# Two attention layers in a fused tower: the weighing products with values as the stationary operand

**Profile.** How to read it: one execution, slowest core, us unless ns; L and a number is a source line. 1 busy time by engine, 2 the same in 40 slices (tenths; PEclk the granted TensorE clock), 3 DMA queues, 4 the chain that set the end, 5 groups by cost and what they waited for, 6 DMA issues and landing times.

```text
span 2913.2 us, 46723 instructions
## 1 busy us (share of the span) xinstructions
PE 2528.7 (87%) x16898; PEld 2002.2 (69%) x16898; DVE 1080.5 (37%) x2299; ACT 1188.3 (41%) x3645; POOL 392.0 (13%) x486
## 2 busy tenths in 40 slices
PE   5676889898898989998898989898988989898988
PEld 4564666767676776767676767767676767777766
DVE  7962334343233424243333334243333333243221
ACT  3231444534344353534344343535344343534433
POOL 0000020212102020212002020202111020212020
PEclk8776989888889898978888888988788887888876
DMA  5652122111120302111121202121121202111100
GB/s 165 151 136 57 34 58 48 37 45 41 34 51 20 69 16 44 40 45 37 34 51 35 54 16 51 34 48 37 30 54 35 51 16 44 37 44 37 30 4 4
DMA packets 349051, 136.68 MB, mean 47 GB/s; under 512 B 294020, under 2 KB 335876, under 8 KB 348740
## 3 DMA queue, kind: packets, MB, share of 16 engines
q1 hardware_dynamic: 347524, 129.11, 18.0%
q10 hardware_dynamic: 1280, 4.20, 0.6%
HBM read 70.37 MB, written 64.23 MB: 46 GB/s over the span
## 4 chain that ended last, share of the span: by engine, by line
issue 64%; PE 18%; POOL 10%; DMA 2%; ACT 2%; DVE 1%; SPq 1%; POOLq 0%; DVEq 0%; ACTq 0%
PE bank L873 8%; POOL rg L1862 3%; POOL rstd L1831 2%; PE bank L744 2%; PE bank L821 2%; PE bank L1104 1%; POOL qk_pad L1884 1%; PE bank L799 1%; PE bank L833 1%; PE bank L962 1%; PE bank L996 1%; ACT arena L1309 1%; PE bank L1011 1%; POOL arena L1824 1%; PE bank L1099 1%
## 5 line engine op out<-in xcount | busy, mean ns | idle before, releaser
L1677 DVE TENSOR_REDUCE negmax<-bank 128x2 f32<-128x512 f32 x512 | 343.4, 687 | 685.1 <-PE bank L962 440.7
L744 PE MATMUL bank<-ident,arena 128*128 128x128 f32 x2342 | 414.4, 306 | 123.7 <-ACT arena L1315 33.5
L873 PE MATMUL bank<-arena 128*128 128x64 f32 (+2 forms) x3200 | 508.7, 296 | 10.2 <-DVE arena L1670 8.6
L873 PEld LDWEIGHTS bank<-arena 128*128 128x128 f32 x3200 | 464.6, 214 | 32.8 <-DVE arena L1670 13.2
L744 PEld LDWEIGHTS bank<-ident,arena 128*128 128x128 f32 x2342 | 307.9, 158 | 250.7 <-issue 135.2
L1315 ACT ACTIVATE arena<-bank 128x512 f32<-128x512 f32 (+1 forms) x512 | 280.7, 548 | 447.0 <-PE bank L744 446.9
L1309 ACT ACTIVATE arena<-bank,negmax 128x256 f32<-128x256 f32 (+1 forms) x1024 | 448.3, 449 | 12.2 <-DVE negmax L1677 12.1
L1831 POOL TENSOR_TENSOR rstd<-ve,minus_half 128x2 f32<-128x2 f32 x96 | 81.4, 848 | 1483.8 <-DVE ve L1568 1231.3
L1309 ACT ACTIVATION_READ_ACCUMULATOR arena<-bank,negmax 128x1 f32 x1024 | 214.6, 210 | 0.0
L1303 ACT ACTIVATE arena<-bank 128x512 f32<-128x512 f32 x128 | 76.5, 597 | 271.0 <-PE bank L873 271.0
L962 PE MATMUL bank<-arena 64*128 64x256 f32 x1024 | 146.8, 405 | 44.8 <-ACT arena L1309 44.8
(11 more groups left out here) (207 smaller groups left out, 3332.9 us busy)
## 6 DMA issues: line engine op xcount, KB each, us to landing
values_d<-arena SPq DMA_DIRECT2D x32, 512.0 KB, 3.8
arena<-values_d SPq DMA_DIRECT2D x32, 512.0 KB, 3.2
heads_d<-arena SPq DMA_DIRECT2D x64, 256.0 KB, 2.1
arena<-heads_d SPq DMA_DIRECT2D x32, 512.0 KB, 5.8
experts_d<-arena SPq DMA_DIRECT2D x16, 512.0 KB, 2.8
arena<-experts_d SPq DMA_DIRECT2D x16, 512.0 KB, 4.1
x0s<-arena ACTq DMA_DIRECT2D x16, 256.0 KB, 4.5
fc_fold<-arena SPq DMA_DIRECT2D x4, 1024.0 KB, 9.5
```

The costliest lines, as they stand in the source:

```text
L744: return pe.transpose(o, i, ident[0:k, 0:k])
L873: last = pe.matmul(o, lhs(i), rhs(i), start=(i == 0), stop=(i == n - 1))
L1677: dve.tensor_reduce(negmax[:, place(p, n), :], S_BANKS[place(p, n)][:].rearrange("p (t j) -> p t j", t=NT), AX.X, ALU.max, negate=True).th ...
```

**Old kernel.**

- median of 3 runs: 2888.14 us (2887.75 to 2891.76)
- profiled execution: 2915.05 us, its span 2913.2 us
- TensorE busy (matmul): 2528.7 us, 87% of the span, 16898 instructions
- VectorE, ScalarE, GpSimd busy: 1080.5, 1188.3, 392.0 us (37%, 41%, 13%)
- mean granted TensorE clock: 0.848
- maxima, L1677: 512, 687 ns each
- exponentials, L1309: 1024, 449 ns each, and 1024 accumulator reads of 210 ns
- copies of transposed probabilities, L1315: 512, 548 ns each

**Task.**

```python
# layer a (L0_ffn)
scores = jnp.einsum('bhid,bhjd->bhij', q * scale, k)
probs = jax.nn.softmax(scores, axis=-1)
attn = jnp.einsum('bhij,bhjd->bihd', probs, v)
# layer b (L1_ffn.attention)
k = jnp.repeat(k, rep, axis=1)
v = jnp.repeat(v, rep, axis=1)
scores = jnp.einsum('bhqd,bhkd->bhqk', q, k) / math.sqrt(HD)
att = jax.nn.softmax(jnp.where(mask, scores, NEG), axis=-1)
y = jnp.einsum('bhqk,bhkd->bhqd', att, v)
return y.transpose(0, 2, 1, 3).reshape(Bt, Tt, DIM) @ wo.T
```

**Patch.** The values become the stationary operand and the transposed probabilities move. Layer a: two heads are weighed together, 64 value columns each, in the two column halves of TensorE. Layer b: four heads together, in four column quarters of 32, of which 16 hold values, one holds ones (its result is the sum of the row, so that the exponentials need no accumulator) and the rest zeros. The results have channels on the partitions; ScalarE copies them to SBUF, TensorE transposes them back into D_BANK, and VectorE scales them from there. The transposed probabilities get 5 buffers instead of 2. Some stages stand in other slots, out3 to rms1, o_mix, out2, att_turn to y2_turn one or so later.

```diff
@@ -67,26 +67,27 @@
     [(FRONT, "squares"), (FRONT, "q_turn"), (LOAD, "load")],
     [(FRONT, "kv_sum")],
     [(FRONT, "out1")],
-    [(FRONT, "norm1"), (MIDDLE, "o_mix", 0)],
-    [(FRONT, "h1_turn"), (MIDDLE, "o_mix", 1), (MIDDLE, "out2", 0), (MIDDLE, "out2", 1)],
-    [(FRONT, "gates"), (FRONT, "v_proj", 0), (FRONT, "v_proj", 1), (FRONT, "v_ship"), (MIDDLE, "norm2")],
-    [(FRONT, "top", 0), (FRONT, "top", 1), (MIDDLE, "h2_turn"), (FRONT, "qk_proj", 0)],
-    [(FRONT, "top", 2), (FRONT, "top", 3), (FRONT, "mix_ship"), (MIDDLE, "lin_proj"), (FRONT, "qk_proj", 1)],
-    [(MIDDLE, "lin_scores"), (FRONT, "qk_proj", 2)],
-    [(MIDDLE, "lin_vals"), (FRONT, "qk_proj", 3)],
-    [(MIDDLE, "out3"), (FRONT, "v_blk", 0), (FRONT, "v_blk", 1)],
-    [(FRONT, "v_mix", 0), (FRONT, "v_back", 0), (MIDDLE, "norm3")],
-    [(FRONT, "v_mix", 1), (FRONT, "v_back", 1), (MIDDLE, "rms1"), (FRONT, "qk_proj", 4)],
+    [(FRONT, "norm1")],
+    [(FRONT, "h1_turn"), (MIDDLE, "o_mix", 0)],
+    [(FRONT, "gates"), (FRONT, "v_proj", 0), (FRONT, "v_proj", 1), (FRONT, "v_ship"), (MIDDLE, "o_mix", 1),
+     (MIDDLE, "out2", 0), (MIDDLE, "out2", 1)],
+    [(FRONT, "top", 0), (FRONT, "top", 1), (MIDDLE, "norm2"), (FRONT, "qk_proj", 0)],
+    [(FRONT, "top", 2), (FRONT, "top", 3), (FRONT, "mix_ship"), (MIDDLE, "h2_turn"), (FRONT, "qk_proj", 1)],
+    [(MIDDLE, "lin_proj"), (FRONT, "qk_proj", 2)],
+    [(MIDDLE, "lin_scores"), (FRONT, "qk_proj", 3)],
+    [(MIDDLE, "lin_vals"), (FRONT, "v_blk", 0), (FRONT, "v_blk", 1)],
+    [(FRONT, "v_mix", 0), (FRONT, "v_back", 0), (MIDDLE, "out3")],
+    [(FRONT, "v_mix", 1), (FRONT, "v_back", 1), (MIDDLE, "norm3")],
+    [(MIDDLE, "rms1"), (FRONT, "qk_proj", 4)],
     [(MIDDLE, "scale1"), (FRONT, "qk_proj", 5)],
     [(MIDDLE, "y_turn"), (FRONT, "qk_proj", 6)],
     [(FRONT, "qk_proj", 7)],
-    [(BACK, "att_norm")],
-    [(BACK, "att_turn"), (MIDDLE, "gqa_proj")],
+    [(MIDDLE, "gqa_proj")],
+    [(BACK, "att_turn")],
     [(BACK, "out4")],
     [(BACK, "rms2")],
     [(BACK, "scale2")],
-    [(BACK, "y2_turn")],
-    [(MIDDLE, "qk_scale"), (MIDDLE, "rope")],
+    [(BACK, "y2_turn"), (MIDDLE, "qk_scale"), (MIDDLE, "rope")],
     [(BACK, "fc", 0)],
     [(BACK, "fc", 1)],
     [(BACK, "fc", 2)],
@@ -112,8 +113,16 @@
             order.append((("a_part", (slot - 23) // 4), FRONT))
         if slot == 3:
             order.append((("a_part", 3), MIDDLE))
+        if slot in (11, 19):
+            order.append((("b_part", (slot - 11) // 8), BACK))
         for lag, *stage in beside:
             order.append((tuple(stage), lag))
+        if slot in (24, 28):
+            order.append((("a_back", (slot - 24) // 4), FRONT))
+        if slot in (0, 4):
+            order.append((("a_back", 2 + slot // 4), MIDDLE))
+        if slot in (12, 20):
+            order.append((("b_back", (slot - 12) // 8), BACK))
         head(slot, "max")
         head(slot - 1, "exp")
         head(slot - 2, "turn")
@@ -128,7 +137,7 @@
 
 
 
-LATE = ("out1", "pj", "norm4", "gqa_proj", "rms1", "rms2", "norm3", "scale2", "lin_scores", "a_part")
+LATE = ("out1", "pj", "norm4", "gqa_proj", "rms1", "rms2", "norm3", "scale2", "lin_scores", "a_back", "b_back")
 
 
 def dve_order():
...
@@ -401,8 +411,9 @@
         heads = v_rows = loop.take(NG, DH)
         picks_th = loop.take(NG, E)
         probs = [loop.take(NT, T) for _ in range(3)]
-        probs_t = [loop.take(512) for _ in range(2)]
-        att = loop.take(NT, H * DH)
+        probs_t = [loop.take(512) for _ in range(5)]
+        att_a = loop.take(2, T)
+        att = [loop.take(NT, 4 * DH) for _ in range(2)]
 
         h2 = loop.take(NT, D)
         h_tb = loop.take(ND, T)
...
@@ -535,6 +546,10 @@
         attn_ready = signal("attn_ready", 1)
         hid_ready = signal("hid_ready", 4)
 
+        def turned(p, n):
+
+            return probs_t[n % 5 if p.stage[0][0] == "b" else 1 + n % 4]
+
         block = ctx.enter_context(nc.Block())
 
 
...
@@ -718,12 +733,13 @@
                 sp.dma_start(v_h[:, t, :], values_d[t * P:(t + 1) * P, :]).then_inc(values_in, 16)
 
             @part
-            def a_part(p, c):
-                sp.wait_ge(v_done.sem, v_done.at(p, 1, ("a_weigh", 4 * c + 3)))
+            def a_back(p, c):
+                sp.wait_ge(d_done.sem, d_done.at(p, 1))
                 cols = slice(256 * c, 256 * c + 256)
-                sp.dma_start(heads_d.rearrange("(t p) m -> p t m", p=P)[:, :, cols], att[:, :, cols]).then_inc(heads_out, 16)
+                sp.dma_start(heads_d.rearrange("(t p) m -> p t m", p=P)[:, :, cols], att[c % 2]).then_inc(heads_out[c % 2], 16)
                 if c == 3:
-                    sp.wait_ge(heads_out, p.sequence(64, 64))
+                    for parity in range(2):
+                        sp.wait_ge(heads_out[parity], p.sequence(32, 32))
                     for t in range(NT):
                         half = slice(t * NG // NT, (t + 1) * NG // NT)
                         sp.dma_start(heads[:, half, :], by_group(heads_d, DH)[:, half, :]).then_inc(heads_in[t], 16)
...
@@ -968,20 +984,35 @@
             def a_turn(p, n):
                 turn_probs(p, n, [(i, j) for j in range(NT) for i in range(NT)])
 
+            def wait_copied(p):
+                pe.wait_ge(t_done.sem, weighed.at(p, 1 + 1))
+
             @part
             def a_weigh(p, n):
                 if n == 0:
                     pe.wait_ge(values_in, p.sequence(32, 32))
-                if n % 4 == 0:
+                if n % 2 == 0:
+                    return
+                if n % 4 == 1:
                     pe.wait_ge(v_done.sem, v_done.at(p, 0))
-                pe.wait_ge(t_done.sem, weighed.at(p, 1 + 1))
-                pt = probs_t[n % 2]
-                for i in range(NT):
-                    o = V_BANK[:, i * 256 + (n % 4) * 64:i * 256 + (n % 4) * 64 + 64]
-                    last = product(o, lambda j: pt[:, j * T + i * P:j * T + i * P + P],
-                                   lambda j: v_h[:, j, n * DH:(n + 1) * DH], NT)
+                wait_copied(p)
+                cols = slice(T * (n % 4 // 2), T * (n % 4 // 2) + T)
+                for j in range(NT):
+                    for k in range(2):
+                        head = n - 1 + k
+                        last = pe.matmul(V_BANK[64 * k:64 * k + 64, cols], v_h[:, j, head * DH:(head + 1) * DH],
+                                         turned(p, head)[:, j * T:(j + 1) * T], start=(j == 0), stop=(j == NT - 1))
                 if n % 4 == 3:
                     last.then_inc(v_full.sem, 1)
+
+            @part
+            def a_back(p, c):
+                bank = d_bank(p)
+                pe.wait_ge(v_done.sem, v_done.at(p, 0))
+                for t in range(NT):
+                    for pair in range(2):
+                        last = transpose(bank[:, (2 * t + pair) * P:(2 * t + pair + 1) * P], att_a[:, pair, t * P:(t + 1) * P])
+                last.then_inc(d_full.sem, 1)
 
             @part
             def v_mix(p, t):
@@ -1112,18 +1143,28 @@
 
             @part
             def b_weigh(p, n):
-                if n == 0:
+                if n % 4 < 3:
+                    return
+                if n % 8 == 3:
                     pe.wait_ge(v_done.sem, v_done.at(p, 0))
-                pe.wait_ge(t_done.sem, weighed.at(p, 1 + 1))
-                pt = probs_t[n % 2]
-                g, s = divmod(n, 4)
-                head = 4 * s + g
-                vals = lambda j: qkv_g[:, j, 320 + s * HD:320 + (s + 1) * HD]
-                pe.matmul(V_BANK[:, head * HD:(head + 1) * HD], pt[:, 0:P], vals(0), start=True, stop=True)
-                last = product(V_BANK[:, 256 + head * HD:256 + (head + 1) * HD],
-                               lambda j: pt[:, (j + 1) * P:(j + 2) * P], vals, NT)
-                if n == H - 1:
+                wait_copied(p)
+                at = T * (n // 4 % 2)
+                for j in range(NT):
+                    for s in range(4):
+                        last = pe.matmul(V_BANK[32 * s:32 * s + 32, at + j * P:at + T], v_pad[:, j, s, :],
+                                         turned(p, n - 3 + s)[:, j * T:T + j * P], start=(j == 0), stop=(j == NT - 1),
+                                         skip_group_check=True)
+                if n % 8 == 7:
                     last.then_inc(v_full.sem, 1)
+
+            @part
+            def b_back(p, half):
+                bank = d_bank(p)
+                pe.wait_ge(v_done.sem, v_done.at(p, 0))
+                for t in range(NT):
+                    for g in range(2):
+                        last = transpose(bank[:, (2 * t + g) * P:(2 * t + g + 1) * P], att_b[:, 2 * half + g, t * P:(t + 1) * P])
+                last.then_inc(d_full.sem, 1)
 
             @part
             def att_turn(p):
@@ -1302,25 +1343,34 @@
             def qk_proj(p, m):
                 act.activation(qk_t[:, m, :, :].rearrange("p a b -> p (a b)"), g_bank(p)[:], ACT.Copy).then_inc(g_done.sem, 1)
 
```

(96 more changed lines are left out.)

**Outcome.** The edit saved 3.7% of the run time.

The kernel after takes 2791.02 us (2789.55 to 2792.33, 4 runs) against 2889.95 us before (2887.75 to 2925.72, 4 runs). The ratio is 0.9626, 95% interval 0.9584 to 0.9669: 99 us less.

What follows compares the result with a forecast made beforehand. TensorE, busy 270.11 of 300 us, was taken to set the end. Savings of 73 us in layer a and 68 in layer b, about 141, of which about 60% (88 us) arrives, gave 2800 us, between 2735 and 2880.

Steps and rivals of the forecast that it cites:

- counted layer a's part as a gain: Layer a's weighing: a pair of heads with its transposes takes 1.29 us against 1.86, 73 us of TensorE over 128 pairs.
- That column tiles overlap: Turned weighing products: instructions alternating between column tiles overlap, as o_mix suggested; two a-heads' 8 instructions take 1.07 us.
- The size of the TensorE saving: Weighing in both layers: about 141 us of TensorE saved, 73 in layer a and 68 in layer b.
- The prices: Weighing before: a-head 0.93 us, b-head 0.67; after: four b-heads 1.39 us, 1.61 with two transposes.
- That 60% of it arrives: Whole kernel: of about 141 us of TensorE saved, 88 us shorten the time; newly exposed waits and the clock take the rest.
- That ScalarE is off the path: ScalarE loses 512 accumulator reads in layer b and gains some copies; neither was expected to count for the time.
- That a falling clock is a danger: TensorE: weighing in bursts leaves idle stretches, after which the granted clock falls; no separate size given.
- The way to the slower side: Column tiles moving 256 columns do not overlap, plus new waits and lower clock: about 2920 us; slower had chance 0.10.

**Why the predicted time was right and its account was not.**

The time was forecast as 2800 us and came out as 2791. The account behind it was that turning the weighing around saves 141 us of TensorE, of which 60% arrives. That is not how the gain came about, and that the two numbers meet is luck.

**The main cause.** In the new order of stages layer b's turned weighing gains and layer a's loses most of that again, while the new order by itself gains nearly as much as the whole change. With nothing but the order changed the kernel took 2819 us, with the kernel before at 2907 on that chip: 88 us. With layer b turned as well it took 2696: 123 more. With layer a turned as well it took 2794: 97 lost. The same two steps taken the other way round give 81 lost for layer a and 107 gained for layer b. With both layers turned and slots 6 to 18 in the old order the time was that of before (ratio 0.9964, 0.9918 to 1.0010). The prediction named the moved stages nowhere and counted layer a's part as a gain: these are its failed steps, and the errors cancelled.

**That column tiles overlap** was right, and the gain hangs on it. With the same instructions kept in one column tile, two a-heads took 1.87 us in place of 1.02; with those of four b-heads kept in two tiles, one after the other, they took 2.10 in place of 0.79, and the kernel 2964 us. The Trainium skill ("TensorE: Matmul & The Clock Gate", Part 3, packing small matmuls) gives 2.38 times for three tiles of 32 columns that move 512; the trace agrees in kind, with 1.87 / 1.02 = 1.8 for two tiles of 64 columns against one, and 2.10 / 0.79 = 2.7 for four tiles of 32, that move 256 and 128, against two.

**The size of the TensorE saving** (141 us, 73 in layer a and 68 in layer b) was near: busy time brought to full clock fell by 2142 - 2018 = 124 us. Layer a's share was 44 to 53 us and layer b's 68 to 77. The prices were off: four b-heads were put at 1.39 us by the pattern of the scores in two row tiles and took 0.79; a b-head before was priced at 0.67 us, where 0.59 was nearly as common, and an a-head at 0.93 where 0.84 was as common.

**That 60% of it arrives** was wrong. Idle time grew by more than the work that went: 385 us before, 544 after. In the split of the span the whole fall stands under the loss to the clock, which went from 387 to 226 us; two executions of one kernel differ in it by 25 us. With layer a turned on top of layer b, 53 us of work went (2071 to 2018) and 126 us of idle time came (418 to 544). The chain is read from the timelines of TensorE and ScalarE between two score products beside fc (the products with the weights w_fc), where every engine works in program order. Before (L744 transposes, the L873 rows of 128x64 weigh an a-head):

```profile
1547.12 1.13 PE L962 MATMUL bank<-arena 64*128 64x256 f32 x8 [1.06 <-ACT arena L1309]
1548.18 1.99 PE L873 MATMUL bank<-arena,w_fc 128*128 128x256 f32 x8
1550.02 0.60 PE L744 MATMUL bank<-ident,arena 128*128 128x128 f32 x4
1550.45 1.00 PE L873 MATMUL bank<-arena 128*128 128x64 f32 x8
1551.29 1.95 PE L873 MATMUL bank<-arena,w_fc 128*128 128x256 f32 x8
1553.39 0.63 PE L744 MATMUL bank<-ident,arena 128*128 128x128 f32 x4
1553.85 1.00 PE L873 MATMUL bank<-arena 128*128 128x64 f32 x8
1555.58 0.70 PE L962 MATMUL bank<-arena 64*128 64x256 f32 x4 [0.72 <-ACT arena L1309]
```

After (L760 transposes, L1003 weighs a pair):

```profile
1503.19 1.13 PE L978 MATMUL bank<-arena 64*128 64x256 f32 x8 [1.90 <-ACT arena L1355]
1504.25 1.99 PE L889 MATMUL bank<-arena,w_fc 128*128 128x256 f32 x8
1506.08 1.04 PE L760 MATMUL bank<-ident,arena 128*128 128x128 f32 x8
1507.05 1.08 PE L1003 MATMUL bank<-arena 128*64 128x256 f32 x8
1508.07 1.99 PE L889 MATMUL bank<-arena,w_fc 128*128 128x256 f32 x8
1509.90 0.60 PE L760 MATMUL bank<-ident,arena 128*128 128x128 f32 x4
1510.17 0.60 ACT L1463 ACTIVATE arena<-bank 128x512 f32<-128x512 f32 x1 [1.15 <-PE bank L889]
1510.80 0.63 ACT L1465 ACTIVATE arena<-arena 128x512 f32<-128x512 f32 x1
1511.34 0.46 ACT L1355 ACTIVATE arena<-bank,negmax 128x256 f32<-128x256 f32 x1
1511.79 0.46 ACT L1355 ACTIVATE arena<-bank,negmax 128x256 f32<-128x256 f32 x1
1512.40 0.92 PE L978 MATMUL bank<-arena 64*128 64x256 f32 x6 [1.90 <-ACT arena L1355]
```

The next scores need the exponentials, which stand on ScalarE behind the Relu and Square of the second fc product (L1463, L1465), which need that product. Before, one head's weighing (0.84 us) stood ahead of the second fc and the other's ran while ScalarE worked, so it cost nothing. After, the whole pair's (1.02 us) and, for every other pair, four transposes (0.44 us) stand ahead of it and nothing is left for the shadow: 8.46 us from scores to scores before, 9.21 after (8.77 without those transposes), with less work on TensorE. From the second fc product to the next scores it is 4.29 us before and 4.33 after, so the added time lies ahead of that product. That the place is behind the wait is supported by the run with the weighing a slot later: the scores' wait fell from 155.9 to 49.3 us and idle time by 52 us. The total still rose by 25 us, as the loss to the clock went to 307 us, from 226 or 251 in two executions of the kernel after. So the place explains the wait and, by this argument, a part of layer a's loss; the rest is open, and no run shows a place where layer a's part gains.

**That ScalarE is off the path** was wrong by 31 to 34 us: that is what putting the 512 accumulator reads back into layer b cost. They are a share of the 107 to 123 us that layer b's part gains.

**That a falling clock is a danger** was right as a mechanism and wrong in direction: the clock rose, from 0.85 to 0.89 or 0.90 over the span. In the old order VectorE did the stage out3 before v_blk, which prepares the product v_mix; TensorE waited 2.24 us for it and ran at 1.2 GHz for 17 us. The new order takes that wait away in all rounds but one; with the order alone changed the loss to the clock was 310 us in place of 387, and with the old order put back under the turned products 331 in place of 226. That this wait is the reason is an inference from where it stands: the order moves many other stages too, and the part of each was not run.

**The way to the slower side** (tiles that do not overlap, 2920 us) was the right rival; the kernel with its products kept out of each other's tiles took 2964 us.

**What to carry to other kernels.**

When a change moves both the work and the order of stages, run the order alone: here it alone was worth 88 us, where the whole change was worth 111 on the same chip, and one half of the intended change was a loss of 97 us that the total hid. Short products turned around pay through overlapping column tiles, but bundling them takes work out of the shadow of another engine and may put it on a chain: read which half of the period has idle time, from the timeline, before moving work into the other half. A wait of 2.24 us costs more than itself where the clock halves with it, as it did here for 17 us.

**What the hardware showed that was not expected.**

Products in different column tiles ran beside each other. Sixteen instructions of four b-heads took 2.10 us in two tiles, one after the other, and 0.79 us when they alternated between four tiles of 32 columns. Eight instructions of two a-heads took 1.87 us in one tile of 64 and 1.02 us in two.

With a gap of 2.24 us on TensorE, which had been busy for 3.41 of 4 us shortly before, the granted clock went to 0.50 (1.2 GHz) for 17 us, in which 32 instructions of v_mix took 3.60 us (1487.98 to 1491.58); in the kernel after the same 32 took 1.84 us (1447.57 to 1449.41):

```profile
1447.57 2.00 PE L1027 MATMUL bank<-arena 64*128 64x64 f32 x32
1449.41 1.08 PE L1094 MATMUL bank<-ow_t,arena 64*128 64x256 f32 x4
```

Similar gaps were followed by 3 to 20 us at that clock; what sets the length was not settled. Nor is a gap always there: with the order alone changed, the clock fell at 1303 us for about 7 us, and TensorE had been busy in every microsecond from 1298.
